# A routed mixture-of-experts stage: expert numbers loaded for four pairs at once, VectorE's numbering in pieces, pairs begun inside one unit list

### Which function is being tuned?

```python
def _ffn(xn, rw, W1, W2):
    ms = jnp.mean(xn * xn, axis=-1, keepdims=True)
    h = xn * jax.lax.rsqrt(ms + RMS_EPS) * rw
    return jax.nn.silu(h @ W1) @ W2
gates = jax.nn.softmax(xf @ router_w, axis=-1)
top_v, top_i = jax.lax.top_k(gates, TOP_K)
masked = jnp.zeros_like(gates).at[jnp.arange(N)[:, None], top_i].set(top_v)
masked = masked / (masked.sum(axis=-1, keepdims=True) + EPS)
routed = jax.vmap(lambda rw_, W1_, W2_: _ffn(xf, rw_, W1_, W2_))(rms_w, w1, w2)
routed_out = jnp.einsum('end,ne->nd', routed, masked)
shared = jax.vmap(lambda rw_, W1_, W2_: _ffn(xf, rw_, W1_, W2_))(rms_w_s, w1_s, w2_s).sum(0)
return (routed_out + shared).reshape(B, T, D)
...
x = _layernorm(x + _L0_ffn_ref(x, ...), axis=-1)
```

### Which lines change?

All three loops now run over one list of 62 units: the 16 shared units, then the 46 pairs (FIRST_DENSE equals all shared units). The turning of a pair's rows and its up matmuls are issued two or three units ahead also across the border of the two kinds. Expert numbers are loaded for 4 pairs at once (3 at the end of a half), already multiplied by the weights' stride, and without the run-time check of their bounds. VectorE takes the first choice, the second choice, the numbering of slots and of tiles, the tiles' scales and the gates of the halves at separate units; the ranks of the second half are copied from PSUM to SBUF first. Weights are halved and lowered for two experts at a unit in place of one. The exponents (ScalarE) and the gates (VectorE) move from between the shared units and the pairs into the pairs.

```diff
+FIRST_DENSE = 16
+BATCH = 4
...
-    dve.tensor_copy(d.expert_row[:, g, :], d.expert[:, :]).then_inc(expert_ready, 1)
+    dve.tensor_scalar(d.expert_row[:, g, :], d.expert[:, :], float(4 * W_PART), None, ALU.mult).then_inc(expert_ready, 1)
...
+        w_flat = w_half[:, :, :].rearrange("p e x -> p (e x)")
-        RANK_AFTER = 4
+        RANK_AFTER = 3
+        EXPONENTS_AT = 20
+        plan = [(i, None) for i in range(FIRST_DENSE)]
+        rest = FIRST_DENSE
+        for n in range(GROUPS * PAIRS_IN):
+            plan.append((None, n))
+            if n % 3 == 2 and rest < DENSE:
+                plan.append((rest, None))
+                rest += 1
...
             def turn_rows(u):
-                n = u - DENSE
+                n = plan[u][1]
                 if n == 0:
-                    pe.wait_ge(slot_ready, GROUPS)
+                    pe.wait_ge(slot_ready, 1)
+                    pe.wait_ge(rank_kept, 1)
...
-            def load_experts(u):
-                g, i = routed_unit(u)
+            def load_experts(n):
+                g, i = divmod(n, PAIRS_IN)
                 if i == 0:
                     pe.wait_ge(expert_ready, g + 1)
-                _, experts_of[u] = nc.values_load_multi_w_load_instructions(
-                    d.expert_row[0:1, g, 2 * i:2 * i + 2], [pe.engine], min_val=0, max_val=ROUTED - 1)
+                pairs = min(BATCH, PAIRS_IN - i)
+                _, loaded = nc.values_load_multi_w_load_instructions(
+                    d.expert_row[0:1, g, 2 * i:2 * (i + pairs)], [pe.engine], min_val=0, max_val=(ROUTED - 1) * 4 * W_PART,
+                    skip_runtime_bounds_check_because="the experts' numbers are cut to the last expert where they are made")
+                for k in range(pairs):
+                    experts_of[n + k] = loaded[2 * k:2 * k + 2]
 
             def weights_of(e, part, k):
-                at = W_PART * part + k * P
-                return w_half[:, bass.ds(e, 1), at:at + P].squeeze(1)
+                return w_flat[:, bass.ds(e + (W_PART * part + k * P), P)]
 
             def up_rows(u):
...
-                load_experts(u)
+                if n % PAIRS_IN % BATCH == 0:
+                    load_experts(n)
...
-            for u in range(DENSE):
-                if u + 2 < DENSE:
+            for u in range(UNITS_ALL):
+                if is_pair(u + 3):
+                    turn_rows(u + 3)
+                if is_pair(u + 2):
+                    up_rows(u + 2)
+                elif u + 2 < UNITS_ALL:
                     up_dense(u + 2)
-                down_dense(u)
+                if is_pair(u):
+                    down_rows(u)
+                else:
+                    down_dense(u)
                 if u == RANK_AFTER:
                     rank(1)
-            for u in range(DENSE, DENSE + 3):
-                turn_rows(u)
-            for u in range(DENSE, DENSE + 2):
-                up_rows(u)
...
@@ scalar
-                if done + u < EXPERTS:
-                    halve_weights(done + u)
-            for part in range(PARTS):
-                exponents(part)
...
+                for i in range(done, min(done + 2, EXPERTS)):
+                    halve_weights(i)
+                done += 2
+                if u == EXPONENTS_AT:
+                    for part in range(PARTS):
+                        exponents(part)
...
@@ vector
-                if u == 1:
-                    number_tiles(0, ends)
-                if u == 3:
-                    choose(1)
-                if u == 6:
-                    ends = place(1)
-                if u == 8:
-                    number_tiles(1, ends)
-            add_dense(DENSE - 1)
-            for g in range(GROUPS):
-                set_gates(dve, chain, d, choice, moe.down_inverse, g, exp_ready)
...
+                if u == 0:
+                    choose_first(1)
+                if u == 2:
+                    choose_second(1)
+                if u == 4:
+                    keep_ranks()
+                    number_tiles(0)
+                if u == 5:
+                    scale_of_tiles(0)
+                if u == 9:
+                    ends = begin_experts(dve, chain, d, d.ranks)
+                if u == 11:
+                    number_slots(dve, chain, d, d.ranks, 1, slot_ready)
+                if u == 14:
+                    number_tiles(1)
+                if u == 17:
+                    scale_of_tiles(1)
+                if u == EXPONENTS_AT + 2:
+                    set_gates(dve, chain, d, choice, moe.down_inverse, 0, exp_ready)
+                if u == EXPONENTS_AT + 5:
+                    set_gates(dve, chain, d, choice, moe.down_inverse, 1, exp_ready)
```

More of the change, by code:

```diff
@@ L598, in find_first, with take_first @@
     return rank, over_experts(r.first[:, :])
-def take_two(dve, chain, r, d, part, shifted, second_ready, both_ready):
+def take_first(dve, chain, r, d, part, shifted, second_ready):
     at = slice(PART * part, PART * (part + 1))
     hit, left = r.hit[:, :, :], r.left[:, :, :]
-    first_pick, second_pick = d.pick[:, 0, at, :], d.pick[:, 1, at, :]
+    first_pick = d.pick[:, 0, at, :]
     dve.wait_ge(shifted, part + 1)
@@ L612, in take_two, with take_second @@
     dve.tensor_reduce(r.second[:, at], left, AX.X, ALU.max).then_inc(second_ready, 1)
+def take_second(dve, chain, r, d, part, second_ready, both_ready):
+    at = slice(PART * part, PART * (part + 1))
+    hit, left = r.hit[:, :, :], r.left[:, :, :]
+    first_pick, second_pick = d.pick[:, 0, at, :], d.pick[:, 1, at, :]
     dve.wait_ge(second_ready, part + 1)
@@ L734, in __init__ @@
         self.passed = s.sb("passed", [P, SLOT_TILES, ROUTED])
+        self.ranks = s.sb("ranks", [P, (GROUP + 1) * ROUTED])
         self.weighed = s.sb("weighed", [P, SLOT_TILES, ROUTED])
@@ L739, in __init__, with begin_experts @@
         self.gate = s.sb("gate", [P, GROUPS, PICKS, GROUP])
-def number_slots(dve, chain, d, rank_ps, g, slot_ready):
-    ranks = rank_ps[:, 0:GROUP * ROUTED].rearrange("p (t e) -> p t e", e=ROUTED)
+def begin_experts(dve, chain, d, rank_ps):
     totals = rank_ps[:, GROUP * ROUTED:(GROUP + 1) * ROUTED]
@@ L754, in number_slots @@
     chain(dve.tensor_tensor(d.begin[:, :], source[:, at], d.count[:, at], ALU.subtract))
+    return source[:, at]
+def number_slots(dve, chain, d, rank_ps, g, slot_ready):
+    ranks = rank_ps[:, 0:GROUP * ROUTED].rearrange("p (t e) -> p t e", e=ROUTED)
     chain(dve.scalar_tensor_tensor(out=d.place[:, :, :], in0=d.begin[:, :].unsqueeze(1).to_broadcast([P, GROUP, ROUTED]),
@@ L761, in number_slots @@
     dve.tensor_copy(d.slot_row[:, g, :], d.slot[:, :, :].rearrange("p k t -> p (k t)")).then_inc(slot_ready, 1)
-    return source[:, at]
 def number_experts(dve, chain, d, g, ends, expert_ready):
@@ L873, in stage_experts @@
         rank_done = s.sem("rank_done")
+        rank_kept = s.sem("rank_kept")
         slot_ready = s.sem("slot_ready")
@@ L899, in stage_experts, with is_pair @@
         block = s.block()
+        w_flat = w_half[:, :, :].rearrange("p e x -> p (e x)")
         ORDER = list(range(ROUTED, EXPERTS)) + list(range(ROUTED))
         FETCHES = PICKS * GROUP
-        RANK_AFTER = 4
-        def routed_unit(u):
-            return divmod(u - DENSE, PAIRS_IN)
+        RANK_AFTER = 3
+        EXPONENTS_AT = 20
+        JOIN_FROM = 4
+        plan = [(i, None) for i in range(FIRST_DENSE)]
[5 more added lines that the diff above has]
+                rest += 1
+        dense_at = [u for u, (i, n) in enumerate(plan) if n is None]
+        pair_at = [u for u, (i, n) in enumerate(plan) if i is None]
+        def is_pair(u):
+            return u < UNITS_ALL and plan[u][0] is None
         def load_of(n):
@@ L1004, in _, with wait_for_down @@
         def _(pe):
+            def wait_for_down(u):
+                if u >= 2 and is_pair(u - 2):
+                    pe.wait_ge(sums_kept, plan[u - 2][1] + 1)
+                elif u >= 2:
+                    pe.wait_ge(added, plan[u - 2][0] + 1)
             def up_dense(u):
-                i, c = divmod(u, CHUNKS)
+                i, c = divmod(plan[u][0], CHUNKS)
                 e = ORDER[i]
                 pe.wait_ge(w_ready, i + 1)
-                if u < CHUNKS:
+                if i == 0:
                     pe.wait_ge(lo_kept, c + 1)
@@ L1024, in down_dense @@
             def down_dense(u):
-                e = ORDER[u // CHUNKS]
+                e = ORDER[plan[u][0] // CHUNKS]
                 if u == 0:
@@ L1028, in down_dense @@
                 pe.wait_ge(lo_ready, u + 1)
-                wait_count(pe, added, u - 1)
+                wait_for_down(u)
                 for t in range(TPC):
@@ L1074, in up_rows @@
                 for j in range(2):
-                    e = experts_of[u][j]
+                    e = experts_of[n][j]
                     for k in range(HT):
@@ L1165, in silu @@
                 wait_count(sc, lo_ready, u - 3)
-                if u < DENSE:
-                    e = ORDER[u // CHUNKS]
```

(57 more changed lines are left out.)

### What did one profiled run look like?

The page is one execution under the profiler, slowest core; times in us unless marked ns, Lnnn a source line. Parts: engine busy times, 40 slices in busy tenths (PEclk is TensorE's granted clock), DMA queues, the critical chain, the costliest instruction groups (busy, mean ns, idle before and its releaser), DMA issues. The chain is left out here.

```text
span 1399.8 us, 24123 instructions
## 1 busy us (share of the span) xinstructions
PE 1097.3 (78%) x7186; PEld 456.7 (33%) x7186; DVE 1065.2 (76%) x1468; ACT 836.1 (60%) x1645; POOL 323.6 (23%) x330
## 2 busy tenths in 40 slices
PE   6855775767720876999999999999999989756885
PEld 1335454555510531222222222222222212143664
DVE  3888896333455348999989899898989989475997
ACT  2315655555521322888878788788878878433544
POOL 3955687004344231000000000000000000012430
PEclk9975787999965875999999999999999999576997
DMA  8400021224311241011101001011000140010002
GB/s 287 141 0 17 36 70 60 75 67 113 95 48 37 73 136 28 20 28 30 27 23 30 24 25 30 23 26 29 28 23 27 30 111 5 9 31 0 1 1 60
DMA packets 79405, 67.31 MB, mean 48 GB/s; under 512 B 11696, under 2 KB 66000, under 8 KB 79312
## 3 DMA queue, kind: packets, MB, share of 16 engines
q1 hardware_dynamic: 75216, 57.81, 14.3%
q0 software_dynamic: 4096, 8.40, 1.9%
HBM read 37.07 MB, written 28.84 MB: 47 GB/s over the span
## 5 line engine op out<-in xcount | busy, mean ns | idle before, releaser
L2019 DVE TENSOR_REDUCE at_peak<-at_score_ps 128x2 f32<-128x1024 f32 x512 | 603.8, 1221 | 57.3 <-PE at_score_ps L1869 52.7
L1960 ACT ACTIVATE at_weights<-at_key_ps 128x512 f32<-128x512 f32 x1024 | 533.0, 602 | 122.9 <-PE at_key_ps L1892 112.2
L1892 PE MATMUL at_key_ps<-queries,keys 50*128 50x512 bf16 x1024 | 319.3, 396 | 34.0 <-ACT at_weights L1960 26.3
L1905 PE MATMUL at_out_ps<-at_weights,at_values 128*32 128x512 f32 x2048 | 287.0, 634 | 0.7 <-ACT at_weights L1960 0.7
L1869 PE MATMUL at_score_ps<-keys,queries 48*128 48x512 bf16 x1024 | 265.9, 402 | 20.3 <-DVE at_peak L2019 14.4
L1892 PEld LDWEIGHTS at_key_ps<-queries,keys 50*128 50x128 bf16 x1024 | 78.0, 95 | 383.1 <-ACT at_weights L1960 347.2
L1265 DVE SCALAR_TENSOR_TENSOR ex_hidden_lo<-ex_hidden,ex_tile_scale,ex_hidden_hi 128x256 f16<-128x256 f32 x92 | 40.5, 481 | 102.8 <-ACT ex_hidden_hi L1189 102.8
L1835 POOL TENSOR_TENSOR at_level<-at_top,at_unit 128x16 bf16<-128x16 f32 x32 | 7.1, 223 | 392.6 <-DVE at_top L2010 392.6
L985 POOL DMA_INDIRECT ex_fetched<-expert_sums,ex_slot_row x64 | 61.9, 967 | 133.5 <-DMA expert_sums<-ex_sums 98.6
L1869 PEld LDWEIGHTS at_score_ps<-keys,queries 48*128 48x128 bf16 x1024 | 57.4, 95 | 100.5 <-DVE at_peak L2019 84.8
L1175 ACT ACTIVATE ex_hidden<-ex_up_ps,ex_tile_scale 128x256 f32<-128x256 f32 x92 | 38.6, 471 | 81.8 <-PE ex_up_ps L1080 78.6
(11 more groups left out here) (323 smaller groups left out, 1705.0 us busy)
## 6 DMA issues: line engine op xcount, KB each, us to landing
keys<-k_terms SPq DMA_DIRECT2D x192, 32.0 KB
queries<-q_terms SPq DMA_DIRECT2D x192, 32.0 KB
expert_rows<-moe_blank SPq DMA_DIRECT2D x2, 2944.0 KB, 16.4
expert_sums<-ex_sums SPq DMA_DIRECT2D x46, 128.0 KB, 1.9
ex_rows<-expert_rows SPq DMA_DIRECT2D x22, 256.0 KB, 3.1
heads_out<-at_out_sb SPq DMA_DIRECT2D x128, 32.0 KB, 1.6
q_terms<-hd_terms SPq DMA_DIRECT2D x8, 384.0 KB, 2.9
k_terms<-hd_terms SPq DMA_DIRECT2D x8, 384.0 KB, 3.4
```

Source lines behind the costliest of these rows:

```text
L1892: pe.matmul(key_ps[at % BANKS][:, :], keys[lines, slot, kt * P:(kt + 1) * P], queries[lines, slot, half * CHUNK:(half + 1) * CHUNK], start ...
L1905: mm = pe.matmul(out_ps[at:at + VCOLS, :], values[:, slot % 2, kt, hh, :], weights[:, kt % 2, hh, half * CHUNK:(half + 1) * CHUNK], start= ...
L1960: sc.activation(weights[:, kt % 2, hh, half * CHUNK:(half + 1) * CHUNK], key_ps[at % BANKS][:, :], ACT.Exp).then_inc(tile_used, 1)
L2019: dve.tensor_reduce(peak[:, slot, half, :, qt:qt + 1], score_ps[half][:, :, :], AX.X, ALU.max).then_inc(peak_done, 1)
```

### What were the times without the change?

| what | before |
|---|---|
| median of 3 runs (lowest to highest) | 1398.61 us (1395.99 to 1402.76) |
| the profiled execution, its own time | 1401.57 us |
| its span | 1399.8 us |
| PE / DVE / ACT / POOL busy, whole span | 1097.3 / 1065.2 / 836.1 / 323.6 us |
| shared units, last matmuls of the first and of the last | 151 to 219 us into the span |
| pairs, down matmuls of the first to those of the last | 235.4 to 395.9 us |
| DVE busy in 150:170, 170:190, 190:210 | 18.66, 18.66, 18.86 of 20 us |
| PE busy in 250:270, 270:290, 290:310 | 14.29, 14.12, 14.29 of 20 us, granted clock 1.00 |
| ACT busy in the same three | 11.92, 10.29, 11.74 of 20 us |
| DVE busy in the same three | 6.14, 7.22, 6.08 of 20 us |
| POOL, indirect sends to DRAM | 64, mean 1228 ns |
| POOL, indirect fetches from DRAM | 64, mean 967 ns, 1.25 us from one to the next (319.75, 321.04, 322.29) |
| attention of layer 1, after this stage | from about 450 us |

### What did the forecast say?

TensorE's own sequence, not its arithmetic, was taken to set the pairs' pace. Terms 23 + 5 + 10 + 4 - 4 = 38 us off 1398.6 gave 1360.6 us; predicted 1361, range 1345 to 1379 us (8 times in 10).

### What happened to the run time?

The kernel now needs 3.8% less time.

| | before | after |
|---|---|---|
| median | 1399.49 us (1395.99 to 1402.76, 4 runs) | 1345.99 us (1338.95 to 1352.74, 4 runs) |
| ratio, 95% interval | | 0.9618 (0.9563 to 0.9672) |
| span of the profiled execution | 1399.8 us | 1336.8 us |
| instructions | 24123 | 23904 |
| first and last down matmul of the pairs | 235.5, 395.7 us | 218.5, 345.0 us |

What follows compares the result with a forecast made beforehand.

Steps and rivals of the forecast that it cites:

- TensorE's unexplained gap lies on the path: Pairs: TensorE idles 1.02 to 1.08 us before the up matmuls, 43.9 us in 43 gaps, while ScalarE waits 66.3 us.
- what the gap is: Ahead of a pair's up matmuls: TensorE reads two expert numbers into registers, about 1.02 us a gap.
- the loads, 23 us net: Pairs: 34 of 46 loads go, saving 35 us; 12 remaining loads cost 1 us more each, giving back 12 us.
- the addresses, 5 us: Between a pair's dynamic matmuls: already multiplied expert numbers shorten small gaps by 0.1 us a pair, 5 us in all.
- the border and the shared units, 10 + 4 us: Shared units to pairs: 13.3 us shrinks to 3, saving 10 us; second-half tiles' scales leaving shared units save 4 us.
- Given back, 4 us: Among the pairs: moved exponents, gates and scales cause short stalls of some 4 us in all.
- The slot numbers of the second half: Second half of the pairs: they come some 15 us later, but its rows are needed only after 18 pairs.
- GpSimd's fetches: Among the pairs: two fetches a pair, 1.25 us each, allow a pair in 2.5 us, just under the new pace.
- The rival: Pairs: 12 eight-register loads give back 50 us, VectorE stalls 15; time about 1406 us; slower was given 0.03.

### Why was the prediction right in its way and too small in its size?

The kernel went from 1399.5 to 1346.0 us, 53.5 us faster; 38 us had been forecast (1361 us, 1345 to 1379). The time lies 1 us inside the range, and that is partly luck: one of the four runs took 1338.95 us, and 5 us that were forecast for something that proved worth nothing made up for part of what the other terms lacked.

**The main cause.** In each pair, between the transposes and the up matmuls that follow them, TensorE's sequencer executed one register load of two numbers (0.54 us) and four instructions that check these numbers against their bounds (0.57 us). Its array stood idle for 1.02 us of this. This, not arithmetic, set the pace of the 46 pairs at 3.56 us. It fell to 2.81 us, and the pairs together took 33.7 us less.

The larger part is the checks: with only these put back, the kernel took 1372.9 us and the pairs ended 25.1 us later (184 instructions, 0.14 us each). Loading for four pairs at once gave less: with one load a pair again and no checks, the kernel took 1352.1 us and the pairs ended 6.8 us later. That it gave so little is the fault of the slow loads of the second half. A load of eight numbers mostly took 0.6 us where it began at a multiple of 32 bytes of its tile and 1.9 us and more where it began 24 bytes past one. With the numbers of both halves laid out at multiples of 32 bytes the kernel took 1334.2 us, and the pairs took 117.3 us, 17.0 less than with one load a pair.

The rest is the closed border between shared units and pairs: the new order with the old loads and checks took 1375.9 us, and the pairs ended 18.1 us earlier than before. The three add up to 25.1 + 6.8 + 18.1 = 50.0 us; the end of the pairs moved by 50.7. Of the 53.5 us, 2.8 are left, less than the runs of one kernel differ.

**Right: TensorE's unexplained gap lies on the path.** The forecast read it from ScalarE's 66.3 us of waiting for TensorE and from the gap of 1.02 us a pair. With only the loads and checks changed, the kernel before fell by 40.0 us, to 1359.5 us.

**Wrong: what the gap is.** The forecast put all of it down to reading two numbers into registers, and never named the checks, although the diff removes them. From start to start, a pair's way from transposes to up was 1.40 us with load and checks, 0.82 us with the load alone and 0.22 us with neither: the load costs 0.60 us and the checks 0.58. (As idle time, the load alone leaves 0.43 us of the 1.02.) The register instructions, which look absent from the profile, stand in its views by line and by tile, so this could have been read before.

**Mis-sized: the loads, 23 us net.** Two errors went the same way, and both made the forecast too small. The gap was taken at 1.02 us, its idle part; counted from start to start a pair without load and checks is 1.18 us shorter, so 34 of them give 40 us and not 35. And the 12 loads that stay were taken to cost 1 us more each, 12 us. The six of the first half cost 0.53 us less than a pair's load and checks before, and the six of the second half 1.09 us more, 3.4 us in all. From these single rows, 34 x 1.18 + 6 x 0.53 - 6 x 1.09 = 36.8 us; measured were 33.7 us for the pairs. With the loads and checks changed alone, the pairs ended 38.4 us earlier.

**Wrong: the addresses, 5 us.** Numbers that come already multiplied were to shorten the gaps between the matmuls. The first, fourth and seventh up matmul of a pair stand 0.25 us apart before (270.69, 270.94, 271.19) and after (252.81, 253.06, 253.30). The register instructions that make the addresses (0.04 to 0.05 us each) are as many as before, 184 at the first of the three lines of up matmuls. This term is nil.

**Right, somewhat small: the border and the shared units, 10 + 4 us.** The first down matmul of a pair moved from 235.5 to 218.5 us, 17.0 us. The last down matmuls of the shared units begin 3.5 us earlier (218.8 to 215.3), and the way from there to the pairs is 13.5 us shorter. The forecast took the border from the two ends of VectorE's timeline; what held it open shows in TensorE's row of the kernel before:

```profile
227.41 0.58 PE L1051 MATMUL ex_rank_ps<-ex_ident,ex_rows 128*128 128x128 f16 x4 [7.84 <-DVE ex_rows_ch L1289]
```

TensorE waited 7.84 us for the copy of the first pairs' rows (226.84), which stood behind the gates (220.28 to 226.8) on VectorE. The changed kernel turns rows and copies them before the shared units end, and has the gates later.

**Given back, 4 us.** Exponents, gates and scales among the pairs held TensorE's up matmuls up by 0.96 us at the scales and 0.58 us at the first gates. The pairs took 126.5 us, against 124.4 in the kernel before with only the loads and checks changed, so about 2 us. The slot numbers of the second half came 21 us later, not 15, and cost nothing: its rows were on their way by 249 us, and its first up matmul was at 275.8 us. GpSimd's fetches did not set the pace either; with the rows of numbers laid out at multiples of 32 bytes the pairs took 2.61 us each, against 2.81.

**The rival.** That eight registers cost more than four times what two do came true, as a gap, in one half of the pairs: 1.8 to 2.5 us against 0.43. By the loads' own lengths it is 1.9 to 2.5 us against 0.54, about four times. It did not turn the sign, as there are only five such loads of eight numbers, and as the checks were gone.

### What carries over to other kernels?

Where a kernel takes addresses from registers, look for TensorE gaps called "issue" (or put down to a copy that was just done) ahead of the first dynamic instruction, and list the register instructions of that line: here the run-time bounds checks of two numbers cost as much as their load. If the numbers are clamped where they are made, drop the checks first, then load several numbers at once, eight (32 bytes) here, and let each load begin at a multiple of 32 bytes; without the last, most of the gain of the larger loads was lost. To price a gap, measure from start to start across it, not by the idle time that the row shows.

### What did the runs show of the hardware?

- A load of 4-byte numbers from SBUF into TensorE's registers mostly took 0.53 to 0.54 us for two numbers (up to 0.83), whatever multiple of 8 bytes they began at. Eight numbers took 0.59 to 0.98 us, mostly near 0.6, where they began at a multiple of 32 bytes of the tile ("in line"), and 1.94 to 2.55 us where they began 24 bytes past one ("out of line"). Six took 0.82 to 1.00 us in line and 1.47 us out of line. When the two halves were swapped, the long loads moved with the addresses. The shortest loads of two numbers and of six and eight out of line (0.53, 1.46 and 1.94 us) lie near one line, with some 0.23 us for each further number.
- The Trainium skill, "Runtime: NRT & Kernel Launch", section "Instruction fetch mechanics", states of register loads: "TENSOR_LOAD ldr is ~200 ns/register even for bulk". An estimate from it is 0.4 us for two numbers and 1.6 us for eight. The page speaks of loads from HBM, and these loads read SBUF. Two numbers (0.54 us) and eight out of line (1.94 us and more) are somewhat above it, while eight in line (0.59 us) are well below it, so there the measurement decides against one price for each register.
- A run-time check of one number was two instructions of TensorE's sequencer (FUSED_REGOPS 0.15 us, SEQ_ASSERT 0.02 us), and two such checks took 0.57 us with the time between them (273.51 to 274.09). Over all pairs it was 0.27 us for each of 92 numbers (25.1 us), as long as four or five of the kernel's matmuls of 128 columns, which start 0.06 us apart (252.81, 252.87, 252.93).
